# Routed score tiles in pairs on four row groups, and side work in smaller pieces at other steps

## The diff under test

- The order of a head's eight tiles becomes shared 0, shared 1, routed 0, routed 1, shared 2, shared 3, routed 2, routed 3 (TILE_AT). At steps 2 and 6 TensorE makes both routed tiles, first four score products, then four rule products, and signals both; at steps 3 and 7 it makes none.
- The rules lie in SBUF in four row groups (quarter even or odd, times two slots) and not in two, so four loads bring them and not two. They have two buffers and not four, and are loaded beside the keys.
- The value product becomes four items of 8 products with 128 columns, where it was four of 2 with 384 and one of 8 with 128. PV comes in two halves of 256 queries per pair of heads, the output product (ao) in four quarters and not two halves.
- Statistics of both norms are taken in two halves at different steps, their moments later. The ternary step comes in two halves. The second half of the keys' projection moves into the batch that uses it.
- Side work stands at other steps, and what VectorE or ScalarE take of step 2 or 6 is taken at step 3 or 7 (LATER).

```diff
...
-FIRST_STATISTICS, FIRST_NORM, SECOND_STATISTICS = (0, 4), (1, 6), (3, 5)
-LOGIT_EXP, ROUTING, ROUTING_STEPS, TERNARY, COUNTS = (4, 3), (4, 4), 12, (6, 1), (7, 6)
+FIRST_STATISTICS, FIRST_MOMENTS, FIRST_NORM = ((0, 0), (0, 2)), (0, 4), (1, 0)
+SECOND_STATISTICS, SECOND_MOMENTS = ((3, 4), (3, 6)), (4, 0)
+LOGIT_EXP, ROUTING, ROUTING_STEPS, TERNARY, COUNTS = (4, 4), (4, 4), 12, ((6, 0), (6, 2)), (7, 7)
...
+TILE_AT = ((0, 0), (1, 0), (0, 1), (1, 1), (2, 0), (3, 0), (2, 1), (3, 1))
 TILES = H * STEPS
...
 BESIDE = {
-    (0, 0): [("AT", 6, 1, -1)], (0, 1): [("AT", 6, 2, -1)], (0, 2): [("qx", 2, 0)], (0, 3): [("AT", 6, 3, -1), ("g", 3, -1)],
-    (0, 4): [("v", 0, 0)], (0, 5): [("v", 1, 0)], (0, 6): [("v", 2, 0)], (0, 7): [("AT", 7, 0, -1), ("v", 3, 0)],
-    (1, 0): [("AT", 7, 1, -1)], (1, 1): [("AT", 7, 2, -1)], (1, 2): [("qx", 3, 0)], (1, 3): [("AT", 7, 3, -1)],
-    (1, 5): [("PV", 3, -1)], (1, 7): [("AT", 0, 0, 0), ("ao", 0, -1)],
-    (2, 0): [("AT", 0, 1, 0)], (2, 1): [("AT", 0, 2, 0)], (2, 2): [("qx", 4, 0)], (2, 3): [("AT", 0, 3, 0)],
-    (2, 4): [("ao", 1, -1)], (2, 5): [("vl", 0)], (2, 6): [("g", 0, 0)], (2, 7): [("AT", 1, 0, 0)],
-    (3, 0): [("AT", 1, 1, 0), ("hT", 0, 1)], (3, 1): [("AT", 1, 2, 0), ("hT", 1, 1)], (3, 2): [("qx", 5, 0)],
-    (3, 3): [("AT", 1, 3, 0)], (3, 4): [("q", 0, 1)], (3, 5): [("PV", 0, 0)], (3, 7): [("AT", 2, 0, 0)],
-    (4, 0): [("AT", 2, 1, 0), ("q", 1, 1)], (4, 1): [("AT", 2, 2, 0)], (4, 2): [("qx", 6, 0)],
-    (4, 3): [("AT", 2, 3, 0), ("lg", 1)], (4, 5): [("g", 1, 0)], (4, 7): [("AT", 3, 0, 0)],
-    (5, 0): [("AT", 3, 1, 0), ("h2T", 0, -1)], (5, 1): [("AT", 3, 2, 0), ("h2T", 1, -1)], (5, 2): [("qx", 7, 0)],
-    (5, 3): [("AT", 3, 3, 0)], (5, 4): [("g", 2, 0)], (5, 5): [("PV", 1, 0)], (5, 7): [("AT", 4, 0, 0)],
-    (6, 0): [("AT", 4, 1, 0), ("oT", 1)], (6, 1): [("AT", 4, 2, 0)], (6, 2): [("k", 0, 1)], (6, 3): [("AT", 4, 3, 0)],
-    (6, 4): [("k", 1, 1)], (6, 5): [("ff", 0, -1)], (6, 6): [("qx", 0, 1)], (6, 7): [("AT", 5, 0, 0)],
-    (7, 0): [("AT", 5, 1, 0)], (7, 1): [("AT", 5, 2, 0), ("ff", 1, -1)], (7, 2): [("qx", 1, 1)], (7, 3): [("AT", 5, 3, 0)],
-    (7, 4): [("un", 1)], (7, 5): [("PV", 2, 0)], (7, 7): [("AT", 6, 0, 0)],
+    (0, 0): [("AT", 6, 1, -1)], (0, 1): [("AT", 6, 2, -1)], (0, 3): [("AT", 6, 3, -1), ("qx", 2, 0)], (0, 4): [("k", 1, 0)],
+    (0, 5): [("v", 0, 0)], (0, 6): [("AT", 7, 0, -1)], (0, 7): [("g", 3, -1)],
+    (1, 0): [("AT", 7, 1, -1)], (1, 1): [("AT", 7, 2, -1)], (1, 2): [("hT", 0, 1)], (1, 3): [("AT", 7, 3, -1), ("qx", 3, 0)],
+    (1, 4): [("PV", 3, 0, -1)], (1, 5): [("PV", 3, 1, -1)], (1, 6): [("AT", 0, 0, 0), ("hT", 1, 1)], (1, 7): [("ao", 0, -1)],
+    (2, 0): [("AT", 0, 1, 0)], (2, 1): [("AT", 0, 2, 0)], (2, 2): [("q", 0, 1)], (2, 3): [("AT", 0, 3, 0), ("qx", 4, 0)],
+    (2, 4): [("ao", 1, -1)], (2, 5): [("ao", 2, -1)], (2, 6): [("AT", 1, 0, 0)], (2, 7): [("ao", 3, -1)],
+    (3, 0): [("AT", 1, 1, 0)], (3, 1): [("AT", 1, 2, 0)], (3, 2): [("g", 0, 0)], (3, 3): [("AT", 1, 3, 0), ("qx", 5, 0)],
+    (3, 4): [("PV", 0, 0, 0)], (3, 5): [("PV", 0, 1, 0)], (3, 6): [("AT", 2, 0, 0)], (3, 7): [("q", 1, 1)],
+    (4, 0): [("AT", 2, 1, 0)], (4, 1): [("AT", 2, 2, 0)], (4, 2): [("lg", 1)], (4, 3): [("AT", 2, 3, 0), ("qx", 6, 0)],
+    (4, 4): [("g", 1, 0)], (4, 5): [("v", 1, 0)], (4, 6): [("AT", 3, 0, 0)],
+    (5, 0): [("AT", 3, 1, 0)], (5, 1): [("AT", 3, 2, 0)], (5, 2): [("h2T", 0, -1)], (5, 3): [("AT", 3, 3, 0), ("qx", 7, 0)],
+    (5, 4): [("PV", 1, 0, 0)], (5, 5): [("PV", 1, 1, 0)], (5, 6): [("AT", 4, 0, 0), ("h2T", 1, -1)], (5, 7): [("v", 2, 0)],
+    (6, 0): [("AT", 4, 1, 0), ("oT", 1)], (6, 1): [("AT", 4, 2, 0)], (6, 2): [("v", 3, 0)], (6, 3): [("AT", 4, 3, 0)],
+    (6, 4): [("k", 0, 1)], (6, 5): [("ff", 0, -1)], (6, 6): [("AT", 5, 0, 0)], (6, 7): [("ff", 1, -1), ("qx", 0, 1)],
+    (7, 0): [("AT", 5, 1, 0)], (7, 1): [("AT", 5, 2, 0)], (7, 2): [("g", 2, 0)], (7, 3): [("AT", 5, 3, 0), ("qx", 1, 1)],
+    (7, 4): [("PV", 2, 0, 0)], (7, 5): [("PV", 2, 1, 0)], (7, 6): [("AT", 6, 0, 0), ("un", 1)],
 }
+LATER = {2: 3, 6: 7}
...
+def taken_at(kind, w, j):
+
+    if j in LATER:
+        return []
+    return [x for k in range(STEPS) if LATER.get(k, k) == j for x in beside(kind, w, k)]
...
-        rules = sb("rules", [P, DEPTH // 2, 2, T], BF16)
+        rules = sb("rules", [P, 2, 2, T], BF16)
...
-        def rule_rows(a, n):
+        def rule_rows(u, n):
 
-            return slice(D * (S * a + n), D * (S * a + n) + NE)
+            return slice(D * (S * u + n), D * (S * u + n) + NE)
...
                     rel, h = divmod(w + 1, H)
                     if scores_ if rel == 0 else after and kind != "pre":
                         scores_are_past(rel, h - 2)
-                        if rel == 1:
-                            sp.wait_ge(k_low, (i + 1) * KC + KC)
+                        sp.wait_ge(k_low, (i + rel) * KC + (h // HG + 1))
                         load_keys(h)
+                        load_rules(i + rel, h)
...
-                    for rel, h in prepares(kind, w):
-                        scores_are_past(rel, h - DEPTH)
-                        load_rules(i + rel, h)
...
                 def low_of_k(n):
-                    taken(pool, i, kind, ("k", n, 1))
+                    taken(pool, i, kind, ("k", n, 1 - n))
...
+                    if scores_ and (w, k) == (1, 0):
+                        low_of_k(1)
...
-                def statistics(k, rows, part=slice(0, QT)):
+                def statistics(k, rows, part):
 
                     for t in range(part.start, part.stop):
-                        n = mark(nc.vector.bn_stats(stats[:, t, :], rows[:, t, :]))
-                    need(n)
+                        stats_at[k] = mark(nc.vector.bn_stats(stats[:, t, :], rows[:, t, :]))
+
+                def moments(k, part=slice(0, QT)):
+
+                    need(stats_at[k])
...
-                        for item in beside(kind, w, j):
+                        for item in taken_at(kind, w, j):
                             name, n = item[0], item[1]
                             if name == "PV":
                                 aux_is_full(dve, i, kind, item)
-                                nc.vector.scalar_tensor_tensor(gT[:, n, :], bank(kind, item)[:], 0.5, gT[:, n, :],
-                                                               ALU.mult, ALU.mult).then_inc(dve_took, 1)
+                                cols = slice(HID * item[2], HID * (item[2] + 1))
+                                nc.vector.scalar_tensor_tensor(gT[:, n, cols], bank(kind, item)[:, 0:HID], 0.5,
+                                                               gT[:, n, cols], ALU.mult, ALU.mult).then_inc(dve_took, 1)
...
-                            if (w, j) == SECOND_STATISTICS:
+                            if (w, j) in SECOND_STATISTICS:
                                 dve.wait_ge(summed, i)
-                                statistics(1, xs)
-                            if (w, j) == TERNARY:
-                                ternary()
+                                statistics(1, xs, half_of(SECOND_STATISTICS.index((w, j))))
+                            if (w, j) == SECOND_MOMENTS:
+                                moments(1)
+                            if (w, j) in TERNARY:
+                                ternary(TERNARY.index((w, j)))
                         if after:
-                            if (w, j) == FIRST_STATISTICS:
+                            if (w, j) in FIRST_STATISTICS:
                                 dve.wait_ge(x_for_norm, i * 16 + 32)
-                                statistics(0, xn)
+                                statistics(0, xn, half_of(FIRST_STATISTICS.index((w, j))))
+                            if (w, j) == FIRST_MOMENTS:
+                                moments(0)
...
                     elif name == "v":
-                        for kc in range(KC):
-                            last = mm(ps[:, 0:V1], hT[:, b % 2, kc, P * n:P * (n + 1)], Wv[:, kc, 0:V1], kc == 0, kc == KC - 1)
-                    elif name == "vl":
                         for t in range(QT):
                             for kc in range(KC):
-                                last = mm(ps[:, P * t:P * (t + 1)], hT[:, b % 2, kc, P * t:P * (t + 1)], Wv[:, kc, V1:H * DV],
-                                          kc == 0, kc == KC - 1)
+                                last = mm(ps[:, P * t:P * (t + 1)], hT[:, b % 2, kc, P * t:P * (t + 1)],
+                                          Wv[:, kc, P * n:P * (n + 1)], kc == 0, kc == KC - 1)
                     elif name == "lg":
...
                     elif name == "PV":
 
-                        taken(pe, i, kind, ("AT", 2 * n + 1, QT - 1, item[-1]))
+                        first = item[2] * (QT // 2)
+                        taken(pe, i, kind, ("AT", 2 * n + 1, first + QT // 2 - 1, item[-1]))
+                        cols = slice(P * first, P * (first + QT // 2))
                         for k in range(QT):
```

(124 more changed lines are left out.)

17 lines of the change are left out of this document (8 added, 9 removed).

## The program it belongs to

```python
h = _layernorm(x) * (1 + ca) + sa
q, k, v, g = h @ Wq, h @ Wk, h @ Wv, h @ Wg          # 8 heads, D = 32, v: 64 per head
...
scores = softmax(einsum('hbtd,dn->hbtn', q, Wgate))  # 4 routed slots, the best 2 are kept
w, idx = top_k(scores, 2)
...
qe = qe * mask[..., None]; ke = ke * mask[..., None]; ve = ve * mask[..., None]
attn = softmax(einsum('rbqhd,rbkhd->rbhqk', qe, ke) / D ** 0.5)
o = einsum('rbhqk,rbkhd->rbqhd', attn, ve)
o = einsum('rbthd,rbth->bthd', o, rw)
x = x + ga * ((o * silu(g)) @ Wo)
h = _layernorm(x) * (1 + cb) + sb
x = x + gb * (ternary(h) @ (ternary(weight) + rram_variation).T)
```

## Where the time went without the edit

| | before |
|---|---|
| median of 3 runs | 1381.46 us (1379.86 to 1389.88) |
| the profiled execution, own time / span | 1379.99 us / 1378.2 us |
| TensorE busy, matmul | 1246.9 us (90%) |
| TensorE weight loads | 791.6 us (57%) |
| VectorE busy | 1131.8 us (82%) |
| ScalarE busy | 992.6 us (72%) |
| GpSimd busy | 826.4 us (60%) |
| granted TensorE clock, mean | 0.961 |
| chain that ended last | PE 54%, DVE 28%, ACT 7%, POOL 5% |

### One profiled run, no edit

One profiled execution on the slowest core, in us unless ns is written; L12 is line 12 of the kernel. 1 busy time (PEld: TensorE's weight loads), 2 busy tenths in 40 slices (PEclk: granted clock), 3 DMA queues, 4 the chain that ended last, 5 costly groups with the idle time before them and its releaser, 6 DMA issues.

```text
span 1378.2 us, 21682 instructions
## 1 busy us (share of the span) xinstructions
PE 1246.9 (90%) x7040; PEld 791.6 (57%) x7040; DVE 1131.8 (82%) x1745; ACT 992.6 (72%) x2648; POOL 826.4 (60%) x989
## 2 busy tenths in 40 slices
PE   7479989998999899999999989898999989998986
PEld 5136555755656555665656556575566655565564
DVE  3478889779997899879997799978898789978973
ACT  2178787777787687777877777886778777777871
POOL 0256565574875567566756649657576766666650
PEclk9579999999999999999999999999999999999998
DMA  6444334342543426343353335434254433533210
GB/s 184 110 125 122 105 91 128 98 110 80 142 113 94 111 66 169 83 119 101 85 147 97 95 94 143 107 84 122 69 141 115 98 85 89 149 104 92 64 39 16
DMA packets 100671, 144.26 MB, mean 105 GB/s; under 512 B 13128, under 2 KB 48328, under 8 KB 100560
## 3 DMA queue, kind: packets, MB, share of 16 engines
q1 hardware_dynamic: 100224, 142.34, 39.2%
q10 hardware_dynamic: 336, 0.54, 0.2%
HBM read 49.75 MB, written 9.19 MB: 43 GB/s over the span
## 4 chain that ended last, share of the span: by engine, by line
PE 54%; DVE 28%; ACT 7%; POOL 5%; issue 2%; DMA 2%; SPq 1%; POOLq 0%; ACTq 0%; DVEq 0%
PE aux L1124 40%; PE scores L1124 14%; DVE nmax L1036 12%; ACT probs L776 5%; DVE probs L961 3%; POOL probs L570 3%; POOL q4m L584 2%; DVE stats L875 1%; DVE gT L1056 1%; DMA M<-mask_rows 1%; DVE stage L1076 1%; DVE gT L1061 1%; DVE mv L880 1%; ACT AT L653 1%; DVE eq L945 1%
## 5 line engine op out<-in xcount | busy, mean ns | idle before, releaser
L776 ACT ACTIVATE probs<-scores,nmax 128x512 f32<-128x512 f32 x1024 | 695.5, 692 | 186.0 <-DVE nmax L1036 184.4
L570 POOL TENSOR_SCALAR probs<-probs,coef 128x512 f32<-128x512 f32 x762 | 565.8, 762 | 420.1 <-DVE coef L956 420.1
L1036 DVE TENSOR_REDUCE nmax<-scores 128x2 f32<-128x1024 f32 x512 | 619.9, 1218 | 59.8 <-PE scores L1124 56.5
L1124 PE MATMUL aux<-ident,probs 128*128 128x128 f32 x3072 | 396.6, 280 | 23.3 <-ACT AT L653 23.3
L1124 PE MATMUL scores<-keys,queries 128*128 128x512 f32 x1024 | 390.4, 471 | 17.5 <-ACT probs L776 16.6
L1124 PEld LDWEIGHTS aux<-ident,probs 128*128 128x128 f32 x3072 | 343.6, 143 | 77.4 <-issue 35.9
L1124 PEld LDWEIGHTS scores<-keys,queries 128*128 128x128 f32 x1024 | 171.5, 195 | 151.8 <-issue 80.9
L961 DVE SCALAR_TENSOR_TENSOR probs<-probs,coef 128x512 f32<-128x512 f32 x256 | 235.3, 920 | 0.9 <-ACT probs L681 0.9
L776 ACT ACTIVATION_READ_ACCUMULATOR probs<-scores,nmax 128x1 f32 x1024 | 215.7, 211 | 0.0
L584 POOL TENSOR_TENSOR q4m<-q,M 128x512 f32<-128x512 f32 x128 | 165.2, 1310 | 48.4 <-DMA M<-mask_rows 37.1
L653 ACT ACTIVATE AT<-aux 128x512 f32<-128x512 f32 x256 | 153.8, 601 | 48.6 <-PE aux L1124 44.8
(11 more groups left out here) (140 smaller groups left out, 970.7 us busy)
## 6 DMA issues: line engine op xcount, KB each, us to landing
queries<-stage SPq DMA_DIRECT2D x508, 128.0 KB, 2.7
q<-q_rows SPq DMA_DIRECT2D x64, 256.0 KB
M<-mask_rows SPq DMA_DIRECT2D x128, 128.0 KB
keys<-kT SPq DMA_DIRECT2D x128, 128.0 KB, 2.6
xn<-x SPq DMA_DIRECT2D x8, 512.0 KB, 4.2
q_rows<-qT SPq DMA_DIRECT2D x8, 512.0 KB, 3.5
xs<-x SPq DMA_DIRECT2D x8, 512.0 KB, 9.1
out<-xh SPq DMA_DIRECT2D x7, 512.0 KB, 8.5
```

Source lines behind the costliest of these rows:

```text
L570: last = nc.gpsimd.tensor_scalar(e, e, coef[:, h % 2, t, s:s + 1], 1.0, ALU.mult, ALU.mult)
L776: e = nc.scalar.activation(probs[:, w % 2, t, s, :], tile[:, n, :], ACT.Exp, bias=nmax[:, w % 2, t, s:s + 1], accum_out=den[:, w % 2, t, s ...
L1036: nc.vector.tensor_reduce(nmax[:, w % 2, t, s0:s0 + 2], tile[:], X, ALU.max, negate=True).then_inc(nmax_ready, 1)
L1124: return nc.tensor.matmul(out_, lhs, rhs, start=start, stop=stop, **kw)
```

## Timing with the edit

Run time went up by 4.4%.

The kernel after takes 1441.54 us (median of 4 runs, 1439.26 to 1450.04), the kernel before, run beside it, 1380.66 us (4 runs). The ratio is 1.044 with a 95% interval of 1.038 to 1.051: 61 us slower, where 28 us faster had been forecast.

A forecast was written before the change was run, and what follows sets the result against it. TensorE was taken as nearly full: 41 us less for rules, 1 more for value products and 3 for PV leave 37 us, 28 kept, so 1381.5 - 28 = 1353.5 us. Predicted 1353 us, range 1322 to 1385.

The forecast's parts named there:

- Rule products in half the time: Routed tiles on TensorE: four row groups carry two tiles' rules in one tile's time, 128 slots of 0.32 us, 41 us saved.
- TensorE bounds the steps: TensorE is nearly full where the change acts, 155.83 of 168 us; of 37 us net saving 28 us show.
- The pair priced at nearly nothing: A pair takes two of three score buffers, so TensorE waits for an exponential one tile nearer; no separate size given.
- the even spread: Side work spread evenly over the steps should take back some of the waits for copies; no separate size given.
- The strongest way to the other side: Paired wait holds back TensorE, starves ScalarE: 0.5 us per pair, 64 us, time 1408 us; slower by over 1%: 0.15.
- The small pieces: Value products in 128 columns cost TensorE 1 us more, PV halves 3 us; VectorE gets 32 more short operations.

## Looking back

### Why the prediction was wrong

The forecast was 1353 us, 28 us less than before; the kernel takes 1441.5, 61 us more. The main cause is the pairing: TensorE makes both routed tiles at one step, waits for a score buffer one tile nearer to do so, and VectorE and ScalarE take that step's side products (transposes, projections and the like) out of their two PSUM banks, the side banks, one step later. With the pairing undone and everything else of the change kept, the kernel took 1384.5 us. With its saving but without the pair (half of the rule products left out, tiles made one by one) it took 1327.3 us, so the pairing costs 114 us gross (1441.5 - 1327.3), 0.9 us for each of 128 pairs. Added to the old kernel, with its old pieces and places, the pairing made 1484.7 us of 1378.3.

How the 114 us divide between the nearer wait and the later emptying of the side banks is not shown. Two findings bear on it:

- The nearer wait is enough for a loss of this size. Put into the kernel that makes its routed tiles one by one, it raised the time by 98 us, from 1384.5 to 1482.3 us. The idle time that it added stood at the score products, which waited 114.7 us for exponentials after 43.4.
- In the changed kernel most of the idle time stands elsewhere. The changed kernel without its pairing has 96 us less idle time of TensorE (111 against 207), and of these 96 us only 28 stand ahead of score products and 67 ahead of side products. In the old kernel with the pairing added, side products wait 100.2 us for VectorE to empty a bank (3.8 before). No run puts off the side work alone.

The steps of the forecast:

- **Rule products in half the time: right.** The forecast was that four on four row groups take the 0.32 us of two, for 41 us less. They keep TensorE busy for 51.9 us after 100.5.
- **TensorE bounds the steps: right, and undersized.** The forecast kept 28 of 37 us. With 50.5 us of rule products left out and no pairing, the kernel became 57 us faster, 1327.3 us after 1384.5.
- **The pair priced at nearly nothing: this is the step that failed.** The forecast named that a pair takes two of three score buffers and that TensorE must wait one tile nearer. It then took the whole of this, less what the even spread gives back, as 9 us out of 37. It had no term at all for side banks that are emptied one step later. The pairing costs 114 us gross, and the nearer wait alone cost 98 us in an unpaired kernel. The way from a free score buffer to the next exponentials goes through three engines in turn: two or four score products, a maximum of 1.22 us, then the exponentials. In one place with the nearer wait alone 3.5 us passed from the start of the products (695.33) to that of the exponentials (698.82), and ScalarE had one tile left to fill them, whose exponentials began at 695.55.
- **The strongest way to the other side: the right direction, too small.** It held that the paired wait starves ScalarE, at 0.5 us for each pair, which gave 1408 us. The nearer wait alone measured 0.76 us for each (98 / 128), the whole pairing 0.9 us, and ScalarE's wait for maxima did grow, from 131.4 us unpaired to 244.8. That the side banks would hold TensorE was not in it.
- **The order of the copies.** ScalarE's side copies ahead of the second tile looked like a cause, since in one place that tile could have had its exponentials from 650.93 us and had them from 654.74. Doing the exponentials first made the kernel 1658.7 us: the copies also empty the two side banks that TensorE needs, and TensorE's side products then waited 158.1 us for copies of transposes after 38.1. This shows what late copies can cost, and the pairing itself puts off those of two steps in eight. With side work put between the pair's two tiles the kernel took 1631.0 us. So neither order repairs a pair in the form that was run; a mixed order, the old times for the copies, and a fourth score buffer were not tried.
- **The small pieces: v right, PV and the output product undersized.** The forecast was 1 us more for v and 3 us for PV. Without the pairing, v takes 64.0 us after 64.3, the PV products 124.4 after 116.9, and the output product, for which the forecast had no term, 54.3 after 50.6. (The forecast's 65.7 us for v is 65.6 by its own figures.) VectorE has 46 more instructions (1791 after 1745) where 32 were forecast. TensorE is busy for 25 us more in all; the rest is not traced to these pieces. The spread gave back 20 us of its idle time, so all that the change does beside the pairing costs 6 us (1384.5 against 1378.3).
- **The clock.** With the nearer wait alone TensorE was busy 49 us longer for the same products, at a mean granted clock of 0.928 and not 0.961. If every part below 1 is at half, 1.2 GHz, an estimate is that 213 us of the span were at half against 108 us (0.144 x 1481.4, 0.078 x 1382.6). So of its 98 us about half is idle time (50 us) and half slower products. In the kernel after, the mean clock is 0.958, nearly as before. Against the kernel with the same saving and no pair (1325.2 us, of which TensorE is busy for 1202.0), 84 of its 114 us are idle time and 31 are busy time.

### What to carry to other kernels

Packing small products of two steps into one slot of TensorE also makes both steps wait for their buffers together, and moves the work that hangs on them. Before doing it, count the buffers and ask when each will be emptied. Here the score ring of three became a ring of two at each pair, the two side banks were emptied a step later, and some 49 us of saved TensorE time came with a cost of 114 us. Two small edits of the old kernel test this beforehand: the nearer wait alone, and the later emptying of the side banks alone. Only the first was run here, and it cost 98 us.

### What the runs showed of the hardware

- **A short VectorE operation that took 4.4 us beside GpSimd.** In the kernel after, a 128x128 scalar_tensor_tensor with two SBUF inputs took 4.41 us in one place, from 657.76 to 662.17 us, and GpSimd was at work from 657.74 to 662.03. TensorE then waited and its clock fell. The timeline, then three windows of it (us, busy us of PE, PEld, DVE, ACT and POOL, granted clock, DMA share, GB/s):

```profile
657.74 2.05 POOL L578 TENSOR_SCALAR probs<-probs,coef 128x512 f32<-128x512 f32 x3
657.76 4.41 DVE L915 SCALAR_TENSOR_TENSOR eq<-ls,order 128x128 f32<-128x128 f32 x1
...
659.74 2.29 POOL L592 TENSOR_TENSOR q4m<-q,M 128x512 f32<-128x512 f32 x2
...
659.92 1.53 PE L1145 MATMUL aux<-ident,probs 128*128 128x128 f32 x12
...
665.38 1.19 PE L1145 MATMUL scores<-keys,queries 128*128 128x512 f32 x2 [3.92 <-ACT probs L787]
...
666.37 2.76 PE L1145 MATMUL aux<-ident,probs 128*128 128x128 f32 x12
```

```profile
657.00:662.00 5.00, 4.45 (x36) 3.53 (x34) 4.85 (x2) 2.25 (x7) 5.00 (x7) 1.00 0.80 198
662.00:665.00 3.00, 0.00 (x0) 0.00 (x0) 2.86 (x7) 1.22 (x3) 0.03 (x1) 0.75 0.59 172
665.00:669.00 4.00, 3.62 (x15) 3.35 (x16) 3.93 (x6) 2.44 (x8) 0.00 (x0) 0.50 0.31 105
```

  Its mean over the 8 batches is 1694 ns in the kernel after, 416 ns before and 579 ns in the unpaired one, so itself it adds 10 us to VectorE's busy time against before and 9 us against unpaired. The Trainium skill, GPSIMD Engine Reference, Key points, says that GpSimd shares its SBUF interfaces with VectorE and contends with VectorE instructions that have two SBUF inputs; these rows fit it, no run isolates it.
- **Products after a stop of TensorE ran at the clock's half level.** In the windows above the granted clock was 1.00 while TensorE was busy for 4.45 of 5 us. It then did nothing for 3 us at a mean granted clock of 0.75, and the next 4 us, with products to do, ran at 0.50, which is 1.2 GHz. Twelve transposes took 1.53 us before the stop and 2.76 us after it. The Trainium skill, TensorE: Matmul & The Clock Gate, Part 1, gives the same two levels.
